# Latent attention: the output projection in three rounded products instead of one four-byte product

**Profiler page.** The page is one execution under the profiler, slowest core; times in us unless marked ns, Lnnn a source line. Parts: engine busy times, 40 slices in busy tenths (PEclk is TensorE's granted clock), DMA queues, the critical chain, the costliest instruction groups (busy, mean ns, idle before and its releaser), DMA issues. The chain is left out here.

```text
span 2726.9 us, 44636 instructions
## 1 busy us (share of the span) xinstructions
PE 2466.3 (90%) x16732; PEld 2002.6 (73%) x16732; DVE 1795.0 (66%) x3098; ACT 1311.7 (48%) x1967; POOL 838.5 (31%) x982
## 2 busy tenths in 40 slices
PE   7999868999999999999999779999678878999998
PEld 5777646677777777777777668888567766888887
DVE  6888855876768676876677556556465556666564
ACT  5666534665655665666666533332243343332322
POOL 1233423444435443534333211121246541010000
PEclk9999988999999999999999979999899998999999
DMA  4111124433343334333433140110201012001000
GB/s 136 29 31 54 29 64 112 122 101 89 105 128 102 101 100 132 94 100 101 137 102 103 46 157 9 49 49 9 108 8 34 21 66 85 9 26 34 8 9 16
DMA packets 126726, 191.90 MB, mean 70 GB/s; under 512 B 34328, under 2 KB 89904, under 8 KB 122864
## 3 DMA queue, kind: packets, MB, share of 16 engines
q1 hardware_dynamic: 124720, 188.52, 22.3%
q10 hardware_dynamic: 1792, 0.53, 0.1%
HBM read 119.49 MB, written 55.34 MB: 64 GB/s over the span
## 5 line engine op out<-in xcount | busy, mean ns | idle before, releaser
L1233 DVE TENSOR_REDUCE l_negmax<-l_mx 128x1 f32<-128x512 f32 (+3 forms) x608 | 393.5, 653 | 138.3 <-PE l_mx L1593 137.2
L1467 ACT ACTIVATE l_Phi<-l_s 128x1024 fp32r<-128x1024 f32 x288 | 295.2, 1025 | 264.4 <-PE l_s L1613 257.8
L1245 DVE TENSOR_TENSOR l_Plo<-l_s,l_Phi 128x1024 fp32r<-128x1024 f32 x288 | 349.7, 1214 | 13.6 <-ACT l_s L1471 13.2
L2684 ACT ACTIVATE m_hidhi<-m_h 128x512 fp32r<-128x512 f32 x168 | 106.3, 633 | 458.9 <-DVE m_h L2535 458.9
L1624 PE MATMUL l_o<-l_Phi,l_V 128*128 128x256 f32 x1152 | 309.2, 290 | 7.3 <-ACT l_Osb L1479 2.7
L1611 PE MATMUL l_s<-l_QA,l_KK 128*128 128x512 f32 x576 | 283.7, 493 | 27.0 <-DVE l_Plo L1245 22.6
L1624 PE MATMUL l_o<-l_Plo,l_V 128*128 128x256 f32 x1152 | 302.4, 284 | 0.0
L1471 ACT ACTIVATE l_s<-l_s 128x1024 f32<-128x1024 f32 x288 | 295.0, 1024 | 0.0
L1593 PE MATMUL l_mx<-l_KK,l_QA 128*128 128x512 f32 (+3 forms) x768 | 273.1, 395 | 16.5 <-DVE l_negmax L1233 8.6
L1624 PEld LDWEIGHTS l_o<-l_Phi,l_V 128*128 128x128 f32 x1152 | 221.6, 192 | 42.2 <-issue 30.6
L1613 PE MATMUL l_s<-l_QB,l_KL 65*128 65x512 f32 x576 | 230.9, 401 | 0.0
(11 more groups left out here) (458 smaller groups left out, 6157.2 us busy)
## 6 DMA issues: line engine op xcount, KB each, us to landing
l_qd<-l_qs SPq DMA_DIRECT2D x256, 128.0 KB, 2.4
l_QA<-l_qd SPq DMA_DIRECT2D x64, 512.0 KB, 3.7
l_QB<-l_qd SPq DMA_DIRECT2D x64, 256.0 KB, 4.4
l_R<-l_rd SPq DMA_DIRECT2D x128, 128.0 KB, 2.9
xs<-next_store SPq DMA_DIRECT2D x32, 256.0 KB, 2.0
l_rps<-l_rp SPq DMA_DIRECT2D x128, 64.0 KB, 1.9
next_rows<-xs SPq DMA_DIRECT2D x6, 1024.0 KB, 6.5
next_store<-in_x SPq DMA_DIRECT2D x4, 1024.0 KB, 10.6
```

Source lines behind the costliest of these rows:

```text
L1233: v.tensor_reduce(negmax[:, n % 2, at + h0:at + h1], piece_of(number, chunk), AX.X, ALU.max, negate=True).then_inc(reduced, 1)
L1245: v.tensor_tensor(Plo[:, s % 3].rearrange("p u h q -> p (u h q)"), S2[s % 2][:, :], Phi[:, s % 3].rearrange("p u h q -> p (u h q)").bitcas ...
L1467: a.activation(Phi[:, s % 3].rearrange("p u h q -> p (u h q)"), S2[s % 2][:, :], ACT.Exp, scale=L_D ** -0.5).then_inc(exped, 1)
```

**Starting point.**

| | before |
|---|---|
| median of three runs | 2730.98 us |
| the profiled execution's own time | 2728.73 us |
| span of its profile | 2726.9 us |
| TensorE busy, whole span | 2466.3 us (90%) |
| VectorE / ScalarE / GpSimd busy | 1795.0 (66%) / 1311.7 (48%) / 838.5 us (31%) |
| mean granted TensorE clock | 0.957 of full speed |
| stretch 800 to 1000 us (inside the stage): TensorE / VectorE / ScalarE / GpSimd busy | 192.43 / 145.87 / 122.88 / 89.72 of 200 us |
| the same stretch, granted clock | 0.99 |
| projection matmuls L1574 | 512 records, 545.7 to 1580.4 us |

**Computes.**

```
def _attention(x, Wq, Wkva, Wkvb, Wo):       # B=4, T=1024, C=256, 16 heads of 64
    q = (x @ Wq) -> heads;  ckv = x @ Wkva   # latent of 32, rope key of 32
    kv = (kv_latent @ Wkvb) -> heads
    q = concat(q_nope, rope(q_rope));  k = concat(kv, rope(k_rope));  v = concat(kv, 0)
    att = softmax(causal(q k^T / 8))
    y = att v, heads side by side
    return y @ Wo
x = x + _attention(rmsnorm(x, w_ln1), ...)
```

**Patch.**

`w2` and `Y` are each kept as a rounded half and the rest (`w2hi`, `w2lo`, `Yhi`, `Ylo`), and the projection is the sum of three products of these. GpSimd multiplies `R` into `Osb` in place; ScalarE copies that to `Yhi` (rounded) at unit 0 of the third step after, GpSimd writes the difference to `Ylo` at unit 1. `Yhi` and `Ylo` have one buffer each where `Y` had two. At the start of the stage VectorE makes `w2lo` in two operations. `cos`, `sin` and the prepared weights lie in other memory, to make room.

```diff
-        w2 = sb("w2", [P, L_PAIRS, C])
+        w2hi, w2lo = (sb(n, [P, L_PAIRS, C], F32R) for n in ("w2hi", "w2lo"))
...
-        Y = sb("Y", [P, 2, L_PAIRS, 2, P])
+        Yhi, Ylo = (sb(n, [P, L_PAIRS, 2, P], F32R) for n in ("Yhi", "Ylo"))
...
+            for half in range(2):
+                v.wait_ge(weights, KC + half + 1)
+                v.tensor_tensor(w2lo[:, 4 * half:4 * half + 4, :].rearrange("p n c -> p (n c)"), S2[half][:, :],
+                                w2hi[:, 4 * half:4 * half + 4, :].rearrange("p n c -> p (n c)").bitcast(F32),
+                                ALU.subtract).then_inc(wlow, 1)
...
             def normal_out(r):
-                quad, grp = r // 4, r % 4
                 settle(normal, 2 * r + 2)
-                if grp == 0 and quad >= 2:
-                    g.wait_ge(freed_v, L.after("out", (quad - 2, 1)))
                 g.wait_ge(rready[r % 2], 32 * (r // 2 + 1))
                 for odd in range(2):
                     rows = slice(64 * odd, 64 * odd + 64)
-                    g.tensor_tensor(
-                        Y[rows, quad % 2, 2 * grp:2 * grp + 2].rearrange("p j t q -> p t j q"),
-                        Osb[rows, r % 3, :, odd * 2 * P:(odd + 1) * 2 * P].rearrange("p t (j q) -> p t j q", j=2),
-                        R[rows, r % 2].rearrange("p t (j q) -> p t j q", j=2), ALU.mult).then_inc(normal, 1)
+                    g.tensor_tensor(Osb[rows, r % 3, :, 0:2 * P], Osb[rows, r % 3, :, odd * 2 * P:(odd + 1) * 2 * P],
+                                    R[rows, r % 2], ALU.mult).then_inc(normal, 1)
+
+            def outputs_low(r):
+                settle(ylow, r + 1)
+                g.wait_ge(yhigh, r + 1)
+                g.tensor_tensor(outputs(r, Ylo), normalized(r), outputs(r, Yhi).bitcast(F32), ALU.subtract)\
+                    .then_inc(ylow, 1)
...
+                if i == 1 and L.is_step(m - 3):
+                    outputs_low(m - 3)
...
                 if t == 0 and m >= 3:
-                    a.wait_ge(normal, 2 * (m - 2))
+                    a.wait_ge(ylow, m - 2)
                 a.activation(Osb[:, m % 3, t, :], O[:, :], ACT.Copy).then_inc(evacuated, 1)
+
+            def outputs_high(r):
+                a.wait_ge(normal, 2 * r + 2)
+                if r >= 4 and r % 4 == 0:
+                    a.wait_ge(filled, L.use["out", (r // 4 - 1, 1)] + 1)
+                a.activation(outputs(r, Yhi), normalized(r), ACT.Copy).then_inc(yhigh, 1)
...
+                if i == 0 and L.is_step(m - 3):
+                    outputs_high(m - 3)
...
-                pe.wait_ge(normal, 8 * quad + 8)
-                for n in range(L_PAIRS):
-                    mm = pe.matmul(PJ[:, 0:C], Y[:, quad % 2, n, t, :], w2[:, n, :], start=(n == 0),
-                                   stop=(n == L_PAIRS - 1))
+                pe.wait_ge(ylow, 4 * quad + 4)
+                parts = [(y, w, n) for n in range(L_PAIRS) for y, w in ((Yhi, w2hi), (Yhi, w2lo), (Ylo, w2hi))]
+                for i, (y, w, n) in enumerate(parts):
+                    mm = pe.matmul(PJ[:, 0:C], y[:, n, t, :], w[:, n, :], start=(i == 0), stop=(i == len(parts) - 1))
                 mm.then_inc(filled, 1)
...
-            pe.wait_ge(weights, 4)
+            pe.wait_ge(wlow, 2)
```

More of the change, by code:

```diff
@@ L971, in latent_attention @@
         wp = sb("wp", [P, KC, 4, 2, P])
-        w2 = sb("w2", [P, L_PAIRS, C])
+        w2hi, w2lo = (sb(n, [P, L_PAIRS, C], F32R) for n in ("w2hi", "w2lo"))
         w_ln = sb("w_ln", [P, KC])
-        cos, sin = sb("cos", [P, TT, P]), sb("sin", [P, TT, P])
+        cos, sin = (nxt.store[:, 0, 4 * i:4 * i + 4].rearrange("p a (b q) -> p (a b) q", q=P) for i in range(2))
         maskT = sb("maskT", [P, P], BF16)
@@ L994, in latent_attention @@
         ks = xb[0:64, 4:8, :].rearrange("p t c -> p (t c)")
-        wqT = Y[:, 0, 0:4].rearrange("p n t q -> p n (t q)")
-        kvbT = Y[:, 0, 4:6].rearrange("p n t q -> p (n t) q")
-        won = Y[0:64, 1].rearrange("p n t q -> p n (t q)")
+        wqT = Osb[:, 1].rearrange("p t (n q) -> p (t n) q", q=2 * P)
+        kvbT = Osb[:, 2, 0].rearrange("p (n q) -> p n q", q=P)
+        won = nxt.store[0:64, 2]
         pairs = Osb[0:64, 0].rearrange("p t (n m) -> p (t n) m", m=P)
@@ L1019, in latent_attention @@
         qact, turned, roped = (signal(n) for n in ("qact", "turned", "roped"))
-        inverse, normal = signal("inverse"), signal("normal")
+        inverse, normal, yhigh, ylow = signal("inverse"), signal("normal"), signal("yhigh"), signal("ylow")
+        wlow = signal("wlow")
         qswap, qstored, mstored, mready = ([signal(f"{n}{i}") for i in range(2)]
@@ L1039, in piece_of, with outputs, normalized @@
             return bank.rearrange("p (h k) -> p h k", h=h1 - h0)
+        def outputs(r, x):
+            return x[:, 2 * (r % 4):2 * (r % 4) + 2].rearrange("p j t q -> p t j q")
+        def normalized(r):
+            return Osb[:, r % 3, :, 0:2 * P].rearrange("p t (j q) -> p t j q", j=2)
         def two(x, m):
@@ L1495, in _ @@
             for half in range(2):
-                a.activation(w2[:, 4 * half:4 * half + 4, :].rearrange("p n c -> p (n c)"), S2[half][:, :],
+                a.activation(w2hi[:, 4 * half:4 * half + 4, :].rearrange("p n c -> p (n c)"), S2[half][:, :],
                              ACT.Copy).then_inc(weights, 1)
```

**Effect.** Run time stayed within half a per cent, down by 0.31%.

| | before | after |
|---|---|---|
| median | 2732.2 us (2727.52 to 2739.91, 11 runs) | 2725.73 us (2716.87 to 2728.91, 11 runs) |
| ratio to before | | 0.9969, 95% interval 0.9958 to 0.9981 |
| the profiled execution's own time | 2728.73 us | 2725.33 us |
| span of its profile | 2726.9 us | 2723.5 us |
| mean granted clock | 0.957 | 0.953 |

What follows compares the result with a forecast made beforehand. The prediction took TensorE, busy 96% of 800 to 1000 us, as the limit. Its terms, -14 + 2 + 1.9 + 1.2, gave about -9 us, -12 with the longer projections: 2720 us, range 2706 to 2733.

Steps and rivals of the forecast that it cites:

- The gain of a projection: Each of 32 projections on TensorE shortens from 3.27 to 2.82 us, 0.45 us less: 14 us gained, somewhat more for longer ones.
- what ScalarE's copies cost among the steps: 64 copies of about 0.6 us ahead of the exponentials mostly fit in ScalarE's idle time; 2 us allowed in all.
- The stage's start: At the start of the stage the second `w2lo` on VectorE puts 1.2 us ahead of the steps.
- The stage's end: The last projection already waits for GpSimd; copy and difference lengthen that wait by 1.9 us.
- One buffer instead of two: Costs nothing, as the next copy comes two units after the projection that it waits for.
- faster by over 0.3%: Outcome for the whole kernel, given chance 0.58; within 0.3% had 0.32, slower by over 0.3% had 0.10.
- My way to a slower kernel: Copies delay exponentials and, through `Plo`, scores by their full 0.6 us: 38 us in 64 steps, ending at about 2758 us.

Runs made afterwards that it cites:

- the second pair: The change and the kernel before each profiled again, nothing changed: the change 2724.19 us median, ratio 0.997; the kernel before 2722.76 us in one execution.

**Why the prediction was right, and where it was off.**

**The main cause.** The kernel is faster because each of the 32 output projections holds up TensorE for less time: 24 rounded matmuls of 128x256 take 2.87 or 2.88 us until the next score, the eight four-byte ones took 3.27 or 3.45 us. That is 14.5 us in the 30 projections among the steps. With the four-byte product put back alone, and all else of the change kept, the kernel took 2749.78 us against 2732.5 us of the kernel before, slower than before instead of faster. So all else in the change together costs time. Of the 24 us by which that kernel is slower than the changed one, the projections explain about 15; for the rest a longer time at the lower clock is an untested guess.

**The gain of a projection: right.** I took the pace of the rounded matmuls from those just ahead of a projection, 0.1175 us each, and got 2.82 us; it was 0.12 us each and 2.87 us. I forecast 14 us and somewhat more; the longer kind of projection (3.45 us) made up for the slightly slower pace. The Trainium skill, "FP8 and Floating Point Precision", section "TensorE Precision Notes", says that a true FP32 product takes four passes through the array. The trace agrees in direction: a four-byte product took two records 0.216 us apart, so 0.43 us, and a rounded one 0.12 us, so the one took 3.6 times as long as the other and not 4 times.

**The step that failed: what ScalarE's copies cost among the steps.** I took the 0.9 us that ScalarE idled ahead of an exponential on average, found that a copy of 0.6 us fits in mostly, and allowed 2 us in all. The stage's steps lost 4.4 us (10.1 us gained where the projections gave 14.5, by the means of two profiles each). Room was not what lacked: between 600 and 1530 us in the kernel before, ScalarE idled 98.5 us ahead of the 53 exponentials that come first in a step, and for less than 0.6 us at only 4 of them. I had not asked when the copy's input is there. The copy stood ahead of the exponential in ScalarE's list and could not start before GpSimd had normalised, and GpSimd can't before the inverted sums are back from DRAM. One of these cases in the kernel after (timeline; the last bracket is idle time and what ended it):

```profile
1501.80 2.64 POOL L1386 TENSOR_TENSOR l_Osb<-l_Osb,l_R 64x512 f32<-64x512 f32 x2 [2.67 <-DMA l_R<-l_rd]
...
1503.03 0.40 PE L1636 MATMUL l_s<-l_QB,l_KL 65*128 65x512 f32 x1
...
1504.47 0.63 ACT L1500 ACTIVATE l_Yhi<-l_Osb 128x512 fp32r<-128x512 f32 x1 [1.49 <-POOL l_Osb L1386]
...
1505.01 1.01 ACT L1482 ACTIVATE l_Phi<-l_s 128x1024 fp32r<-128x1024 f32 x1
```

ScalarE stood still for 1.49 us until GpSimd had finished, copied for 0.63 us, and only then, at 1505.01 us, began the exponential, without idle time, though TensorE had finished its scores at 1503.4 us. Between 600 and 1530 us ScalarE stood still like this 14 times, 8.2 us in all. At 8 of these the exponential was held up, by 7.0 us together (from the end of its scores, less the 0.04 us that pass there at the least); at the other 6 TensorE's scores came later still. The 39 other copies of the stretch held their exponentials up by 1.4 us together, so a copy whose input is there on time costs little.

The delay goes on through `Plo` to TensorE, whose wait ahead of the scores rose from 20.9 and 20.6 us to 26.1 and 27.7 us. With the four-byte product put back it was 25.9 us, so the shorter projections are not its cause. With the copy and GpSimd's difference each moved one unit later, and the copy so behind the exponentials, but nothing left out, that wait fell to 23.4 us, the steps took 1100.5 us instead of 1106.3 and 1103.5, and the kernel 2721.87 us against 2732.5. With copy and difference left out and two buffers again it was 22.8 us, 1097.3 us and 2713.84 us. So the place in the list carries 3.5 of the 6.2 us that the change added to the wait, and the work itself little (0.6 us more wait than with copy and difference left out). The other 2 us stay in both, and I did not trace them. By the steps and by the whole kernel the moved copy is less clearly better: two profiles of one kernel differ by up to 3.5 us, and the intervals of the ratios overlap. The Trainium skill, "PSUM — Partial Sum Buffer", section "Engine vs sequencer instructions", says that ScalarE's queue is strictly first in, first out. The trace agrees: in all 14 cases the exponential started behind the copy that waited, also where its scores had been finished earlier.

**The stage's start: right in what I named.** I allowed 1.2 us for the second `w2lo`; the first product after it started 1.0 us later, and with `w2lo` left out alone it was back. That the first score came 3 us later than before in the two traces (2.8 us in the second pair, counted from the stage's start) is for the rest not shown to belong to the change: four variants of the change with the same loads, on another chip than the second pair, started their first rotation of the queries as early as before.

**The stage's end: right in its direction.** I added 1.9 us for copy and difference and left out that the two last projections also get shorter. Measured was 1.1 us more from the last score to the last addition (30.1 against 29.0 us, means of two profiles each), so this term came out 0.8 us too high.

**One buffer instead of two: no cost seen, but not for the reason I gave.** I had said that the copy comes two units after the projection whose buffer it reuses. ScalarE's list runs ahead of TensorE: 13 copies between 600 and 1530 us waited for the end of the projection, 22.0 us in all. After each of them ScalarE still idled 1.3 us or more for the scores, so no exponential was held up. This was not tried by itself.

**The sum.** I had -14 + 2 + 1.9 + 1.2, about -9 us, and leaned to -12 for the longer projections. In the stage it was -14.5 + 4.4 + 1.1 among steps and end and, with 3.0 us at the start, -6.0 us. The whole kernel moved by -8.5 and -8.2 us by its two ratios, 2732.2 to 2725.73 us by the medians, inside my range. That is 0.6 to 0.8 of the 11 us that I forecast. Its 0.31% lies at the very edge of the "faster by over 0.3%" that I held likeliest, and the interval, 0.19 to 0.42%, does not decide on which side. The difference to the stage's 6.0 us is within what the later stages, which the change doesn't touch, scatter. My way to a slower kernel, all 64 copies delaying TensorE by their full length (38 us), did not come about: the steps lost 4.4 us, and most copies held nothing up.

**What to carry to other kernels.**

Where one engine works in order and is the limit, price a change at each of its blocks by the distance to the next instruction, before and after, and not by busy time. Before an added operation goes ahead of critical work on a side engine, ask not only whether it fits in that engine's idle time but when its input is there on the latest steps; put it behind the critical work if that may come late. Profile the same kernel twice before explaining a difference of 3 us in a span of 1100.

**What I had not expected of the hardware.**

The stages behind the changed one scatter by more than the change is worth, and go with the granted clock. From the stage's last addition to the end of the span the eight profiles took 1143.1 to 1153.5 us, though that code is the same in all. The shortest had TensorE at the lower of its two clock levels (granted clock 0.5) for 88.7 us between 1900 and 2330 us (the kernel before, second profile), the longest for 116.1 us (the copy a unit later); with the four-byte product put back it was 119.5 us and 1151.9 us. The five between them had 92.2 to 105.8 us of it, and 1145.0 to 1148.5 us. Busy times and the granted clock of that stretch (us, then for TensorE, weight load, VectorE, ScalarE and GpSimd the busy us and instructions; clock; share and GB/s of the transfers), the kernel before, second profile, and the copy a unit later:

```profile
1900.00:2330.00 430.00, 339.25 (x1965) 290.78 (x1964) 251.05 (x505) 158.75 (x299) 177.36 (x165) 0.90 0.14 51
```

```profile
1900.00:2330.00 430.00, 338.43 (x1909) 289.65 (x1908) 246.05 (x496) 156.01 (x294) 173.64 (x162) 0.87 0.14 51
```

A clock of 0.90 against 0.87 of full speed over 430 us, in the same code. What sets the clock there is open. So two profiles can differ by 10 us outside the changed code, and the stretch that a change touches has to be read by itself.
